# Ten identity matmuls, not seven, on TensorE ahead of the first tiles

### What does this kernel compute?

```python
x = x + L0(x)   # x @ W0.T + 0.5 * (x @ A0[label]) @ Bw.T
x = x + L1(x)   # per sequence: einsum('bct,bcd->bdt', x, weights[condition])
x = x + L2(x)   # x @ W2.T + 2 * top-2 gated low-rank experts
x = x + L3(x)   # x @ W3.T + b + coeff * (x @ (2 * mask - 1))
```

### What was edited?

The constant WARM goes from 7 to 10, so three more matmuls of the 128x128 fp32 identity with itself stand between the wait for the identity and the first product. Nothing else differs.

```diff
@@ -57,7 +57,7 @@
     LOW0 = A0 + ER
     STEPS = 2 * KT
     FIRST = 2
-    WARM = 7
+    WARM = 10
     LANG_BIAS = 5.0
     cuts = [0, 388, 774, NEXT]
```

### Where does the old version spend its time?

How to read it: one execution, slowest core, us unless ns; L and a number is a source line. 1 busy time by engine, 2 the same in 40 slices (tenths; PEclk the granted TensorE clock), 3 DMA queues, 4 the chain that set the end, 5 groups by cost and what they waited for, 6 DMA issues and landing times.

```text
span 640.1 us, 13073 instructions
## 1 busy us (share of the span) xinstructions
PE 631.5 (99%) x4222; PEld 437.5 (68%) x4222; DVE 450.4 (70%) x699; ACT 468.6 (73%) x740; POOL 13.6 (2%) x25
## 2 busy tenths in 40 slices
PE   8999999998999999999999999999999999999997
PEld 7999999863757575757474747474747474748473
DVE  5722212389978787878787878787878787878774
ACT  5422113489888888888879797979797979797973
POOL 3200000200000000000000000000000000000000
PEclk9999999999999999999999999999999999999999
DMA  8511050999697969796979797979797979797950
GB/s 329 159 63 37 33 188 21 337 372 384 234 342 263 355 251 346 258 355 253 347 260 350 257 343 265 343 265 331 277 341 267 336 273 332 276 328 280 338 220 33
DMA packets 89521, 170.26 MB, mean 266 GB/s; under 512 B 9763, under 2 KB 14755, under 8 KB 89507
## 3 DMA queue, kind: packets, MB, share of 16 engines
q1 hardware_dynamic: 89218, 169.69, 75.1%
q10 hardware_dynamic: 288, 0.40, 0.3%
HBM read 161.67 MB, written 8.39 MB: 266 GB/s over the span
## 4 chain that ended last, share of the span: by engine, by line
PE 96%; ACT 2%; DMA 1%; issue 1%; DVE 0%; ACTq 0%; POOL 0%; POOLq 0%
PE d L897 32%; PE c L859 26%; PE r L779 8%; PE r L836 8%; PE c L779 5%; PE c L873 3%; PE r L823 3%; PE d L779 3%; PE turn_ps L881 3%; ACT w_right L435 2%; PE c L871 1%; PE r L868 1%; DMA m_raw<-in_w 1%; PE c L897 1%; PE c L806 0%
## 5 line engine op out<-in xcount | busy, mean ns | idle before, releaser
L435 ACT ACTIVATE w_right<-mask_right,minus_c,twice_c 128x512 f32<-128x512 int32 x256 | 188.1, 804 | 0.0
L435 ACT ACTIVATE w_left<-mask_left,minus_c,twice_c 128x512 f32<-128x512 int32 x256 | 185.6, 803 | 0.1
L626 DVE TENSOR_TENSOR w_right<-w_right,q_raw 128x1024 f32<-128x1024 f32 x128 | 154.1, 1223 | 36.8 <-ACT w_right L435 36.7
L859 PE MATMUL c<-pv_hi,yt 128*128 128x448 f32 (+1 forms) x512 | 163.9, 386 | 0.0
L626 DVE TENSOR_TENSOR w_left<-w_left,q_raw 128x1024 f32<-128x1024 f32 x128 | 154.7, 1221 | 7.3 <-ACT w_left L435 6.4
L897 PE MATMUL d<-w_right,x3t 128*64 128x512 f32 (+1 forms) x512 | 112.7, 587 | 3.1 <-DVE w_right L626 3.1
L897 PE MATMUL d<-w_left,x3t 128*64 128x512 f32 (+1 forms) x512 | 115.2, 592 | 0.0
L859 PEld LDWEIGHTS c<-pv_hi,yt 128*128 128x128 f32 x512 | 96.2, 188 | 17.3
L859 PE MATMUL c<-pv_lo,yt 128*128 128x512 f32 (+1 forms) x256 | 97.3, 380 | 0.0
L897 PEld LDWEIGHTS d<-w_right,x3t 128*64 128x64 f32 x512 | 36.0, 137 | 77.1 <-issue 54.4
L897 PEld LDWEIGHTS d<-w_left,x3t 128*64 128x64 f32 x512 | 33.9, 136 | 57.5 <-issue 47.5
(11 more groups left out here) (112 smaller groups left out, 687.5 us busy)
## 6 DMA issues: line engine op xcount, KB each, us to landing
mask_left<-in_mask SPq DMA_DIRECT2D x128, 512.0 KB, 6.8
mask_right<-in_mask SPq DMA_DIRECT2D x128, 512.0 KB, 8.7
x_in<-in_x SPq DMA_DIRECT2D x16, 512.0 KB, 6.3
out_x<-out_sb SPq DMA_DIRECT2D x31, 256.0 KB, 4.8
a_raw<-in_labelers SPq DMA_DIRECT2D x32, 128.0 KB, 4.2
q_raw<-in_w3t SPq DMA_DIRECT2D x8, 512.0 KB, 5.2
m_raw<-in_m2ext SPq DMA_DIRECT2D x7, 580.0 KB, 9.4
m_raw<-in_w SPq DMA_DIRECT2D x6, 512.0 KB, 3.2
```

The lines of the kernel that those rows point to most:

```text
L435: ins = nc.scalar.activation(slot(s, False)[:, b, :], slot(s)[:, b, :], ACT.Identity, scale=twice_c[:, bass.ds(2 * q + b, 1)], bias=minus_ ...
L626: nc.vector.tensor_tensor(slot(s, False), slot(s, False), wide, ALU.add).then_inc(w_ok, 1)
L859: ins = mm(c_ps[h][:, 0:n_cols], yt[:, k, a, :], b[:, k, cols], start=(k == 0 and n == 0), stop=False)
```

### How long did it take before?

| what | before |
|---|---|
| median of three runs | 642.84 us (642.12 to 642.93) |
| the profiled execution's own time | 641.93 us |
| its span | 640.1 us |
| PE busy | 631.5 us (99%) |
| PE weight loads busy | 437.5 us (68%) |
| VectorE, ScalarE busy | 450.4 us (70%), 468.6 us (73%) |
| PE's share of the chain that ended last | 96% |
| granted TensorE clock, mean | 1.0 |

### What happened to the run time?

Run time stayed within half a per cent, down by 0.13%.

| | seven (before) | ten (after) |
|---|---|---|
| median | 642.90 us, 22 runs | 641.92 us, 22 runs |
| lowest and highest | 641.62, 643.51 us | 641.53, 642.63 us |
| the profiled execution's own time | 641.93 us | 642.27 us |
| its span | 640.1 us | 640.5 us |

The ratio is 0.9987, with a 95% interval of 0.9981 to 0.9993: about 1 us faster. The medians hide that the 22 runs of seven make two groups: five from 641.62 to 641.81 us and one at 642.12, then sixteen from 642.47 to 643.51 us. The runs of ten make one group: 19 of 22 lie up to 642.12 us, where the lower group of seven does, and three from 642.27 to 642.63 us. So the change does not make every execution faster; it takes the upper group away. The traced execution of seven is one of the lower group, and the traced one of ten lies above its kernel's median, which is why the two spans stand the other way round than the medians.

What follows compares the result with a forecast made beforehand. Where the change acts, the first tiles (transfer, GpSimd's diagonal, ScalarE's rounding) bound the kernel, not TensorE. About 1.3 us of added records fill 1.52 us idle, early gains are mostly lost: sum 0, so 642.7 us, range 642.0 to 643.4.

Steps and rivals of the forecast that it cites:

- within 0.2%: Whole kernel: the time stays within 0.2% of before, chance 0.92; faster or slower by over 0.2%, 0.04 each.
- 0, give or take 0.15 us: Net change of the whole kernel: the idle stretch is filled, and early gains are mostly lost at the wait for VectorE.
- That the three more fit into the idle stretch: Ahead of the first product: six more records, about 1.3 us, fill the 1.52 us idle; product at most 0.1 us late.
- That early gains are lost where TensorE waits for VectorE: At 10.78 us, products with the low part wait for VectorE, so what is won ahead is mostly lost.
- only the tail of the third can shrink, by about 0.1 us: Early products start when ScalarE releases them, at 6.08, 6.44 and 6.85 us, leaving only about 0.1 us to gain.
- The strongest way to slower: Added matmuls run slower or start late; their whole 1.3 us carries to the end, giving 644.1 us.

### Why was the prediction right in size and wrong in its sum?

The forecast was no change beyond 0.2%: 642.7 us within 642.0 to 643.4. The kernel came out 0.13% faster (0.07 to 0.19%), at a median of 641.92 us, which is 0.08 us under that range. The call "within 0.2%" held; the sum of "0, give or take 0.15 us" did not. The call held because a gain of 0.98 us is still less than 0.2% (1.3 us), and not because the sum was right.

- **The main cause.** With seven identity matmuls TensorE idles for 1.25 us between them and the first product (its weight loads for 1.5 us), and in most executions, as we conclude from the times, it then runs the first products at 1.2 GHz rather than 2.4 GHz. Ten matmuls fill most of that stretch. The pair of kernels with a shifted start shows the mechanism: with the program started 2.3 us later, the trace of seven shows products 0.32 us apart until about 12 us, and the first 18 take 5.06 us instead of the 3.66 of the unshifted trace; with ten under the same shift they are 0.18 us apart. The median times were 645.36 us with seven and 644.33 us with ten, the same 1.0 us as between the unshifted kernels (642.90 and 641.92).
- **That the three more fit into the idle stretch** was right. They were reckoned at 1.3 us, to end at about 6.15 us; they ended at 5.63 us, as the last of them already ran faster (274 ns for a record against 421). The first product waited for its tile, not for them.
- **That early gains are lost where TensorE waits for VectorE** at 10.8 us was right for the executions traced. In the trace of ten the first product starts 0.18 us earlier, the weight loads wait 0.33 us at 10.9 us, and the products behind them start 0.1 us later than with seven. It says nothing of an execution that meets the first products at 1.2 GHz: with seven and the start moved, the 19th product came 1.08 us later after the start of the identity matmuls than without, and of that 0.97 us was left at the end of the span.
- **The step that failed** is "only the tail of the third can shrink, by about 0.1 us". It took the one trace of seven for every execution. In that trace the products ran at the full rate from the fourth on, so faster early products had nothing to give. In the trace of seven with its start moved they had: its first 18 products took 1.4 us longer, and 1.0 us of it stayed to the end. The 22 runs of seven fall into two groups, six up to 642.12 us and sixteen from 642.47 us on, and the trace is of the lower one. The range of the three runs at hand (642.12 to 642.93 us), taken as noise, held part of that step.
- **The strongest way to slower**, that the added matmuls fall behind the tiles and cost 1.3 us, did not happen.
- **It is the work in the stretch, not the added instructions.** With three matmuls of 8 columns in the place of the added three of 128, the two groups stayed: six of twelve runs lay at 643.05 us or above, and the ratio to seven was 1.0001 (0.9989 to 1.0012).
- **The seven were worth something already.** Without any, the products ran 0.32 us apart until about 12 us in the trace, and the median was 644.12 us, beside 643.13 us for seven on that chip.

The Trainium skill, in "TensorE: Matmul & The Clock Gate", Part 1, says that the decisions of the gate, which grants TensorE its clock, are not aligned with the kernel's start, and that the number of slow matmuls therefore varies from run to run. The traces agree: with the start moved by 2.33 us and a shorter wait (0.93 us against 1.25), the same seven matmuls and products met the half level for some 4 us instead of none from the fourth product on.

What stays open: no trace of the unshifted kernel of before caught an execution of its upper group; the profiled ones took 641.93 and 641.79 us and, with the three matmuls of 8 columns added, 641.78 us. That the executions of the upper group lose their time in the way the shifted trace shows is concluded from sums, and not shown. The slow products cost 1.4 us there and 1.0 us of it reached the end of the span; the two groups lie about 1.4 us apart (641.8 and 643.2 us). The upper group plus the shift, 643.2 + 2.33 = 645.5 us, falls near the shifted runs (645.36 us); with the upper group measured on the chip of those runs, whose median is 643.46 us, it is 645.8 us.

Nor is it shown that the shift brought the slow kind about. All seven shifted runs of seven matmuls are of it, against eleven of 16 unshifted ones on the same chip. If each run had that chance, seven of seven would come about 7% of the time (an estimate). What does not hang on this is the spacing of the products in the pair of traces.

### What carries over to other kernels?

Where work is put ahead of the first products to raise TensorE's clock, see whether it reaches up to them: here seven matmuls followed by an idle microsecond left 16 of 22 runs in the slower group, and ten, which nearly close the gap, left two of 22 that high. Look at all run times before taking a trace for the kernel: where they form two groups, ask which one the trace is of, and try moving the program's start by a few microseconds to see the other; here 2.3 us was enough in the one trace taken. A gain that removes the upper group shows in the median and in the spread, and may not show in a pair of traces.

### What was not expected of the hardware?

The profile's column of the granted clock doesn't show the half level that the spacing of the products points to. In the windows of the kernel with seven identity matmuls, started 2.3 us later (us, PE busy and count, weight loads, VectorE, ScalarE, GpSimd, clock, DMA share, GB/s), it reads 1.00 in two stretches of 3.80 us, while one holds 11 matmul starts and the other 23:

```profile
8.10:11.90 3.80, 3.77 (x11) 3.61 (x12) 2.24 (x5) 2.56 (x5) 1.32 (x2) 1.00 1.00 380
13.20:17.00 3.80, 3.80 (x23) 3.80 (x23) 3.37 (x3) 2.59 (x3) 1.74 (x3) 1.00 1.02 419
```

The level has to be read from the spacing of like matmuls: 0.32 against 0.18 us for 386 to 388 columns. The busy share, 3.77 of 3.80 us, doesn't show it either.
